# The first mixture in 72 blocks of 256 slots with streamed, stationary weights and rows that carry their ticket; the context router's sums in quarters

**Profile.** One profiled execution on the slowest core, in us unless ns is written; L12 is line 12 of the kernel. 1 busy time (PEld: TensorE's weight loads), 2 busy tenths in 40 slices (PEclk: granted clock), 3 DMA queues, 4 the chain that ended last, 5 costly groups with the idle time before them and its releaser, 6 DMA issues. The chain is left out here.

```text
span 2529.0 us, 47635 instructions
## 1 busy us (share of the span) xinstructions
PE 1997.3 (79%) x15352; PEld 1364.8 (54%) x15353; DVE 1273.0 (50%) x4266; ACT 1070.1 (42%) x1943; POOL 765.3 (30%) x836
## 2 busy tenths in 40 slices
PE   6999996999996986777069999998564699993840
PEld 3776774777775774555046666665333455551530
DVE  4666664666666974565232222222797333431128
ACT  2555553555552543333023333333676345441213
POOL 0000000000000111666535555554122034444642
PEclk9999998999998987777579999999777789886875
DMA  3111111111101203342111111110210322200225
GB/s 127 39 37 30 35 27 44 48 41 46 41 17 61 65 30 110 60 87 39 19 25 37 37 36 37 36 36 24 76 47 16 107 51 83 76 18 17 68 85 155
DMA packets 135774, 131.15 MB, mean 52 GB/s; under 512 B 79338, under 2 KB 89049, under 8 KB 135418
## 3 DMA queue, kind: packets, MB, share of 16 engines
q1 hardware_dynamic: 114428, 105.56, 15.5%
q0 software_dynamic: 18944, 20.13, 3.0%
q10 hardware_dynamic: 2304, 4.20, 0.4%
HBM read 61.71 MB, written 36.59 MB: 39 GB/s over the span
## 5 line engine op out<-in xcount | busy, mean ns | idle before, releaser
L2042 DVE COPY gated_y<-psum 128x128 f32<-128x128 f32 x136 | 39.7, 292 | 344.7 <-PE psum L1993 344.7
L2024 ACT ACTIVATE gated_hT<-psum 128x512 f32<-128x512 f32 x136 | 81.2, 597 | 292.1 <-PE psum L1983 292.1
L1941 POOL DMA_INDIRECT first_out<-gated_y,gated_ticket x136 | 138.4, 1018 | 158.6 <-DVE gated_y L2042 128.0
L1543 POOL DMA_INDIRECT second_in<-second_ticket,second_index x128 | 124.7, 974 | 146.6 <-DVE second_index L1533 106.4
L1977 PE MATMUL psum<-first_e_wg,gated_xT 128*128 x272 | 150.1, 634 | 15.3 <-ACT gated_xT L2016 7.5
L1934 POOL DMA_INDIRECT gated_xs<-first_rows,gated_ticket x136 | 138.7, 1020 | 72.3 <-issue 42.5
L1543 POOL DMA_INDIRECT first_in<-first_ticket,first_index x128 | 129.1, 1009 | 94.5 <-DVE first_index L1533 55.0
L1993 PE MATMUL psum<-first_e_wd,gated_hT 128*128 x1088 | 144.7, 276 | 0.9 <-DVE gated_y L2042 0.6
L1978 PE MATMUL psum<-first_e_wu,gated_xT 128*128 x272 | 139.8, 596 | 0.0
L244 POOL TENSOR_TENSOR rotary_norm_rstd<-rotary_norm_var,half 128x4 f32<-128x4 f32 x16 | 16.2, 1010 | 387.2 <-DVE rotary_norm_var L207 387.2
L1993 PEld LDWEIGHTS psum<-first_e_wd,gated_hT 128*128 128x128 f32 x1088 | 132.1, 192 | 1.9 <-issue 1.5
(11 more groups left out here) (417 smaller groups left out, 5028.2 us busy)
## 6 DMA issues: line engine op xcount, KB each, us to landing
first_rows<-X SPq DMA_DIRECT2D x16, 512.0 KB
recurrence_picks_rows<-first_out SPq DMA_DIRECT2D x16, 512.0 KB, 3.8
returned<-context_zeros SPq DMA_DIRECT2D x16, 512.0 KB, 5.9
last_rows<-returned SPq DMA_DIRECT2D x16, 512.0 KB, 4.4
strided_cT<-in_ctx_last SPq DMA_DIRECT2D x16, 320.0 KB, 3.3
rotary_xs<-in_x SPq DMA_DIRECT2D x16, 256.0 KB, 2.7
X<-in_x SPq DMA_DIRECT2D x1, 4096.0 KB, 14.8
rotary_kT<-rotary_k_flat SPq DMA_DIRECT2D x64, 64.0 KB, 1.9
```

What stands on the lines that cost most here:

```text
L1543: pool.indirect_dma_start(array, bass.IndirectOffsetOnAxis(ap=self.index[q][j][:, k, t:t + 1].bitcast(U32), axis=0), self.ticket[q][j][:, ...
L1941: pool.indirect_dma_start(returned, bass.IndirectOffsetOnAxis(ap=ticket[u % UNROLL][:, :].bitcast(U32), axis=0), y[u % 2][:, :], None, bou ...
L2024: act.activation(hT[(u - 1) % 2][:, :, :].rearrange("p k q -> p (k q)"), turn_bank[(u - 1) % 2], ACT.Copy)\
```

**Old kernel.**

| | before |
|---|---|
| median of 3 executions | 2531.16 us (2528.29 to 2535.82) |
| the profiled execution, its time and its span | 2530.78 us, span 2529.0 us |
| TensorE busy, products / weight loads | 1997.3 us (79%) / 1364.8 us |
| VectorE, ScalarE, GpSimd busy | 1273.0, 1070.1, 765.3 us |
| bytes moved by DMA, mean rate, rate of the busiest 1/40 of the span | 131.15 MB, 52 GB/s, 155 GB/s |
| gated experts, ticketed scatter of rows (line 1941) | x136, mean 1018 ns |
| gated experts, gather of rows (line 1934) | x136, mean 1020 ns |

**Task.**

```python
# second sublayer, its last part
ff = jax.nn.relu(x @ ffn_w1 + ffn_b1) @ ffn_w2 + ffn_b2        # hidden 512
x = _layer_norm(x + ff, ln3_g, ln3_b)

# third sublayer: 8 experts, top 2, hidden 512, no capacity
logits = flat_x @ Wr
top_vals, top_idx = jax.lax.top_k(logits, TOP_K)
rw = jax.nn.softmax(top_vals.astype(jnp.float32), axis=-1)
combine = jnp.sum(rw[..., None] * jax.nn.one_hot(top_idx, NUM_EXPERTS), axis=1)
g = jnp.einsum('nc,ech->neh', flat_x, Wg)
u = jnp.einsum('nc,ech->neh', flat_x, Wu)
h = jax.nn.silu(g) * u
eo = jnp.einsum('neh,ehc->nec', h, Wd) * DEPTH_SCALE
out = jnp.einsum('ne,nec->nc', combine, eo)

# sixth sublayer: its router has a hidden layer of 512, then 8 sums a row
logits = jax.nn.relu(x @ rw1 + rb1) @ rw2 + rb2
vals, ids = jax.lax.top_k(logits, K)                           # K = 2, then experts with capacity 512
```

**Change tried.** The lists of the first mixture now hold rows of 129 words: 128 features and the ticket. GpSimd scatters them (a row once for each pick, so ScalarE makes a second copy), and the table of rows and the gather are gone. The plan cuts blocks of 256 slots, 72 in all, and SyncE writes 256 blank rows behind the end of each expert's list, at an address read from the counts. The weights of a block's expert (three tiles of 256 KB) are streamed from DRAM through rings of three. The gate and up weights are the stationary operand, so the hidden tile comes out already turned. In the context stage the projections and weightings of values go by HALVES (0, 2, 1, 3, 4, 6, 5, 7), so that the half of the array changes with each product; the router's four sums go to four quarters of the partitions, with weights padded from 8 to 32 columns, and a matrix of zeros and ones (`g_add`) adds the quarters when the sums are turned. The second router still sends 4-byte tickets.

The diff, cut; of the gated experts only the new lines are shown, the old ones stand above.

```diff
-REGION = B * S + P
-NBLK = 2 * B * S // P + E
+BLOCK = 2 * P
+REGION = B * S + BLOCK
+NBLK = 2 * B * S // BLOCK + E
+DW = D + 1
...
+        HALVES = sorted(range(BG), key=v_col)
...
-                        for b in range(BG):
+                        for b in (range(BG) if strided else HALVES):
...
-                    for e in (1, 0):
-                        for j in range(2):
-                            g = 2 * G + j
-                            pe.wait_ge(share_copied, g + 1)
-                            pe.wait_ge(v_ready, g + 1)
-                            if e == 0 and again(G):
-                                pe.wait_ge(router.placed, g - 1)
-                            for c in range(BG):
-                                t, b = divmod(c, 2)
-                                if t % 2 == e:
-                                    rows = slice(v_row(c), v_row(c) + S)
-                                    i = pe.matmul(bank(j, HEADS[e])[:, v_col(c) * S:(v_col(c) + 1) * S],
-                                                  v[q][j][rows, v_col(c), :], shareT[j][rows, t // 2, S * b:S * (b + 1)],
-                                                  start=True, stop=True, skip_group_check=True)
-                            if e == 0:
-                                i.then_inc(weighted, 1)
+                    for j in range(2):
+                        g = 2 * G + j
+                        pe.wait_ge(share_copied, g + 1)
+                        pe.wait_ge(v_ready, g + 1)
+                        if again(G):
+                            pe.wait_ge(router.placed, g - 1)
+                        for c in HALVES:
+                            t, b = divmod(c, 2)
+                            rows = slice(v_row(c), v_row(c) + S)
+                            i = pe.matmul(bank(j, HEADS[t % 2])[:, v_col(c) * S:(v_col(c) + 1) * S],
+                                          v[q][j][rows, v_col(c), :], shareT[j][rows, t // 2, S * b:S * (b + 1)],
+                                          start=True, stop=True, skip_group_check=True)
+                        i.then_inc(weighted, 1)
...
+        if self.carry:
+            self.sent_rows = [[[sb(f"rows{k}{q}{j}", [P, TG, DW]) for j in range(2)] for q in range(2)] for k in range(2)]
+        else:
+            self.rows = [[sb(f"rows{q}{j}", [P, GC]) for j in range(2)] for q in range(2)]
+            self.ticket = [[sb(f"ticket{q}{j}", [P, 2 * TG], I32) for j in range(2)] for q in range(2)]
...
-            i = pe.matmul(bank[0:E, :], self.w2[:, k, :], self.h[j][:, k, :], start=k == 0, stop=k == HB - 1)
+            i = pe.matmul(bank[QC * k:QC * (k + 1), :], self.w2[:, k, :], self.h[j][:, k, :], start=True, stop=True,
+                          skip_group_check=True)
         i.then_inc(self.sums_done, 1)
...
-                i = pe.matmul(to, self.sums[j][:, t * P:(t + 1) * P], self.core.ident[0:E, 0:E], start=True, stop=True,
+                i = pe.matmul(to, self.sums[j][:, t * P:(t + 1) * P], self.add[:, :], start=True, stop=True,
...
+                what = self.sent_rows[k][q][j][:, t, :] if self.carry else self.ticket[q][j][:, k * TG + t:k * TG + t + 1]
                 pool.indirect_dma_start(array, bass.IndirectOffsetOnAxis(ap=self.index[q][j][:, k, t:t + 1].bitcast(U32), axis=0),
-                                        self.ticket[q][j][:, c:c + 1], None, **bounds).then_inc(self.sent[q][j], 16)
+                                        what, None, **bounds).then_inc(self.sent[q][j], 16)
...
+                        first, second = (router.sent_rows[k][last[1]] for k in range(2))
                         for j in range(2):
-                            outer[j].on_scalar(act, G, res[j], router.rows[last[1]][j])
+                            if pair_exists(last[0] - 1):
+                                router.wait_sent(act, last[0], last[1], j)
+                            outer[j].on_scalar_tiles(act, G, res[j], first[j])
+                        for j in range(2):
+                            act.wait_ge(outer[j].applied, G + 1)
+                            act.activation(second[j][:, :, 0:D], first[j][:, :, 0:D], ACT.Copy)\
+                               .then_inc(router.copied_rows, 1)
                         for j in range(2):
                             router.copy(act, 2 * G + j, j, route_bank(j))
                         for j in range(2):
-                            act.wait_ge(outer[j].applied, G + 1)
-                            act.activation(core.X[:, group(2 * G + j)], router.rows[last[1]][j][:, :], ACT.Copy).then_inc(kept, 1)
+                            act.activation(core.X[:, group(2 * G + j)].rearrange("p (t d) -> p t d", d=D), first[j][:, :, 0:D],
+                                           ACT.Copy)
...
+                sp.wait_ge(tail_ready, 1)
+                for e in range(E):
+                    count = sp.value_load(counts[0:1, e:e + 1], min_val=0, max_val=B * S)
+                    sp.dma_start(dispatched[bass.ds(count + e * R, BLOCK), :].rearrange("(t p) d -> p t d", p=P), tail[:, :, :])\
+                      .then_inc(closed, 16)
+                sp.wait_ge(closed, 16 * E)
...
+        def turn(G, u, ring):
+
+            return UNROLL // ring * G + u // ring + 1
 
         with nc.Block() as block:
             @block.sync
             def _(sp):
                 def body(G):
                     for u in range(UNROLL):
+                        b, i = UNROLL * G + u, u % RING
+                        row = sp.value_load(plan["block_row"][0:1, bass.ds(b, 1)], min_val=0, max_val=E * REGION - BLOCK)
+                        e = sp.value_load(plan["block_expert"][0:1, bass.ds(b, 1)], min_val=0, max_val=E - 1)
+                        at = sp.snap(e * HID)
                         if again(G):
+                            sp.wait_ge(stored[u % 2], 32 * turn(G - 1, u, 2))
+                            sp.sem_inc(storing, 1)
+                        sp.dma_start(xs[u][:, :, :], dispatched[bass.ds(row, BLOCK), :].rearrange("(t p) d -> p t d", p=P))\
+                          .then_inc(x_loaded[u], 16)
+                        if u >= RING or again(G):
+                            sp.wait_ge(up_done, 2 * (b - RING + 1))
+                            sp.sem_inc(storing, 1)
+                        sp.dma_start(wg[i][:, :], dram["e_wg"][:, bass.ds(at, HID)]).then_inc(w_loaded[i], 16)
+                        sp.dma_start(wu[i][:, :], dram["e_wu"][:, bass.ds(at, HID)]).then_inc(w_loaded[i], 16)
+                        if u >= RING or again(G):
+                            sp.wait_ge(out_done, 2 * (b - RING + 1))
+                            sp.sem_inc(storing, 1)
+                        sp.dma_start(wd[i][:, :, :].rearrange("p k d -> p (k d)"), dram["e_wd"][:, bass.ds(at, HID)])\
+                          .then_inc(wd_loaded[i], 16)
 
                 bodies(sp, body)
 
             @block.gpsimd
             def _(pool):
                 def give_back(G, u):
+                    for t in range(2):
+                        pool.wait_ge(y_ready, 2 * (UNROLL * G + u) + t + 1)
+                        pool.sem_inc(storing, 1)
+                        pool.indirect_dma_start(returned,
+                                                bass.IndirectOffsetOnAxis(ap=xs[u][:, t, D:DW].bitcast(U32), axis=0),
+                                                y[u % 2][:, t, :], None, bounds_check=returned.shape[0] - 1,
+                                                oob_is_err=False).then_inc(stored[u % 2], 16)
 
                 def body(G):
+                    for u in range(UNROLL):
+                        give_back(G, u)
+
                 bodies(pool, body)
                 for j in range(2):
+                    pool.wait_ge(stored[j], 32 * NBLK // 2)
 
             @block.tensor
             def _(pe):
                 def turn_x(G, u):
+                    if u == UNROLL:
+                        G, u = G + 1, 0
                     b = UNROLL * G + u
+                    pe.wait_ge(x_loaded[u], 16 * (G + 1))
                     if not is_zero(b):
                         pe.wait_ge(x_copied, b)
+                    for t in range(2):
+                        i = pe.transpose(x_bank[:, t * P:(t + 1) * P], xs[u][:, t, 0:D], core.ident[:, :])
+                    i.then_inc(x_turned, 1)
+
+                def products(G, u, m):
+                    b, i = UNROLL * G + u, u % RING
+                    if m == 0:
+                        pe.wait_ge(x_copied, b + 1)
+                        pe.wait_ge(w_loaded[i], 32 * turn(G, u, RING))
+                    if not is_zero(b):
+                        pe.wait_ge(h_ready, 2 * b + m - 1)
+                    for bank, w, done in ((gate_bank(m), wg[i], gate_done), (up_bank(m), wu[i], up_done)):
+                        for k in range(2):
+                            col = (2 * m + k) * P
+                            r = pe.matmul(bank[:, k * BLOCK:(k + 1) * BLOCK], w[:, col:col + P], xT[u % 2][:, :], start=True,
```

(128 more changed lines are left out.)

176 lines of the change are left out of this document (38 added, 138 removed).

**Forecast.** TensorE was taken to set the pace in the gated experts and to be nearly full in the context stage. Sum: 2531 - 53 - 5 - 23 - 8 + 8 = 2450 us, range 2408 to 2495.

**After the run.** The kernel now needs 4.9% less time.

The changed kernel takes 2408.3 us (median of 4, 2405.36 to 2409.91) against 2531.11 us before: ratio 0.9512, 95% interval 0.9494 to 0.9529, a gain of about 123 us where 81 were forecast. The time lies at the lower bound of the forecast range, which was 2408 us.

The account below looks back on a forecast made before the run.

Parts of the forecast that it names:

- the block of 256 slots with the edges of its loop: Gated experts: 72 blocks at about 5.7 us make 410 us; with 15 us of edges, about 53 us saved.
- the router's sums in quarters: Context router's four sums, 56.3 us in 128 instructions: quarters take off 40%, about 23 us.
- turns of the hidden tile: Gated experts: turning the hidden tile takes 0.44 us per block of 128; a block of 256 drops two turns (0.88 us).
- order of the halves: Context stage: the new order of the halves may give 8 us.
- loss in the feed-forward stage: Feed-forward stage, where GpSimd's sends delay the norms: wider rows and ScalarE's second copy cost about 8 us.
- strongest case for a slower kernel: Gated experts: transfers sustain only 120 GB/s, a block takes 8.6 us, kernel about 2660 us; slower overall given 0.08.
- Plan and start: First mixture: planning on half the entries and a start without ticket and gather save some 5 us.

**Why the prediction was right in its direction and too small in its size.**

The kernel became 123 us faster (2531.1 to 2408.3 us), where 81 were forecast, because TensorE, which sets the pace in both stages that the change touches most, has less to do there. The gated experts give 76 us and the context stage 46 us. The forecast mechanisms were there; two terms of its sum were too small: the block of 256 slots with the edges of its loop (53 us for the experts, 76 measured), and the router's sums in quarters (23 us, 41 measured).

**The turns of the hidden tile were the largest single part, as forecast.** The prediction took 0.44 us a block of 128 for them. With stationary weights alone put into the old kernel, blocks of 128 kept, the time fell by 53 us (ratio 0.9793), and the stretch of results in the experts from 463.6 to 411.2 us. That is somewhat less than 136 x 0.44 = 59 us.

**The term of the block was mis-sized.** The prediction gave a block of 256 slots 5.7 us and 15 us to the edges of the loop. The block took 5.46 us, and the edges nothing: 71 x 5.46 us is the whole 387.7 us between the first result and the last. These two come to 0.24 x 72 + 15 = 32 us. The miss was 23, since the forecast subtracted from the whole stage of about 480 us, start and drain included. What it overlooked were waits: over the stretch of results TensorE was busy 446.0 of 463.6 us before, 395.8 of 411.2 us with stationary weights alone, and 386.8 of 387.7 us in the changed kernel. So of the 23.5 us that the block of 256 gives beyond the stationary weights 14.5 are waits that are gone, and 9.0 busy time, though 72 blocks of 256 hold 1024 slots more than 136 of 128. With stationary weights alone most of the waits stood ahead of the gate product (4.9 us for ScalarE's copy of the turned rows, 4.3 us in which nothing that the profile shows was waited for), and 2.9 us were for the gathered rows. Which part of the change ended them (the longer block, the missing gather, fewer loads of addresses) was not separated.

**The term of the router's sums was mis-sized most for its size.** The prediction took 40% off 56.3 us, 23 us, without working that share out; the only price beside it was a factor of 1.87 from products on two halves (118 and 63 ns). Four products on four quarters of the array ran at the same time: 15.4 us, a factor of 3.66. With the sums put back into the same 8 partitions the kernel took 2448.75 us, 40 us more, so all of the difference of the busy times (40.9 us) is on the path. One pair of groups in the context stage shows it, before and after, both at a granted clock of 1.00:

```profile
2138.80 7.03 PE L1398 MATMUL psum<-second_h,second_w 128*8 128x512 f32 x16
```

```profile
2072.85 1.92 PE L1407 MATMUL psum<-second_h,second_w 128*32 128x512 f32 x16
```

The Trainium skill, page "TensorE: Matmul & The Clock Gate", section "Part 3: Packing small matmuls", lists 2.38x for three column tiles of 32 with 512 columns and says that products on different tiles start nearly together. The factor of 3.66 for four tiles here agrees with it in kind.

**The order of the halves was forecast at 8 us, and no run separates its worth from nothing.** With the old order put back into the changed kernel the time was 2411.87 us against 2408.3, with ratios to the kernel before of 0.9529 and 0.9512 whose intervals overlap. The new order does halve what an instruction of the weightings costs, at either level of the clock. The old order took 2.00 us for 16 instructions at a granted clock of 1.00 (kernel before), and 3.64 us at 0.50 (changed kernel with the old order put back):

```profile
2150.76 2.00 PE L1033 MATMUL psum<-context_shareT,context_v 64*128 64x64 f32 x16
```

```profile
1988.78 3.64 PE L1037 MATMUL psum<-context_shareT,context_v 64*128 64x64 f32 x16 [0.63 <-DVE second_index L1551]
```

The new one took as long for 32, at 1.00 and at 0.50 (changed kernel):

```profile
1913.28 2.00 PE L1035 MATMUL psum<-context_shareT,context_v 64*128 64x64 f32 x32
...
2082.38 3.68 PE L1035 MATMUL psum<-context_shareT,context_v 64*128 64x64 f32 x32 [2.58 <-DVE second_index L1548]
```

That is 125 against 62 ns, and 228 against 115 ns. Two things stand against that. The old order did the odd tiles ahead of the wait for VectorE's places of the second router, and the new one has the wait ahead of everything: 17.9 us in all, 2.3 to 2.8 us in seven of the eight pairs of groups. And these seven pairs ran at 0.50, where six of eight began at 1.00 in the kernel before; that the wait brings the lower clock is not shown, as the old order in the changed kernel had halves of pairs at 0.50 behind waits of 0.2 and 0.6 us.

The same section of the skill says that a weight load overlaps running products only when it goes to other rows of the array. The halving, when the row half changes each time, agrees with it. The experts do not: there the weights fill all 128 rows, and instructions of 128 columns with new weights each took 111 ns against 216 ns for 256 columns, so the loads were hidden on the same rows as well, and the measurement decides.

**The loss in the feed-forward stage came as forecast, 5.6 us for 8, from one of the two causes named.** The copy of the rows for the second pick stood on ScalarE ahead of the copy that the router waits for. With the copy moved behind it, the stage up to the start of the plan took 296.9 us, where four traces with the copy ahead have 302.5 to 303.7 and the kernel before has 297.4. The kernel's time was 2399.6 us, about 8 us less, with intervals that just meet. The wider rows cost GpSimd nothing (974 against 972 ns a send).

**The strongest case for a slower kernel did not come.** The prediction feared that the 180 GB/s of streamed weights and rows could not be sustained. It was: the experts moved 191 GB/s at a DMA share of 0.64. With nearly all weight transfers left out the ratio to the kernel before was 0.951 against 0.9512.

**Plan and start** saved 6.6 us where 5 were forecast. All errors but the one on the halves lay on the same side: 23 us in the experts, 18 in the sums, 2 each in the feed-forward stage and the start. That the time came out at the end of the range (2408 us) is the sum of these, and not a case that the prediction had worked out.

**What to carry to other kernels.**

Where TensorE is full, ask which operand should be stationary: if the product comes out in the layout that the next one needs, the turns between them go, and the weight loads of float32 instructions of 128 columns stayed hidden here (111 ns each). Narrow products (8 to 32 output rows) belong in different quarters of PSUM's partitions, even if they must be added up later; price them by the number of tiles at work (four gave 3.66 here), and not by what two halves gave. When a loop is reordered to fill the array, look at which wait moves ahead of it: a semaphore that guarded half of the work can come to guard all of it. And before two traces are compared by the length of a stage, compare the granted clock in it: the same code took 315.0 us in the context stage at 0.81 and 321.0 us at 0.79.

**What the runs showed of the hardware.**

Sixteen instructions of 512 columns on quarters of the array took 1.92 us, where sixteen on the same partitions took 7.03 us, both float32 and at a granted clock of 1.00. Products on 64 rows of the array cost half as much when the row half changed with each as when runs of them used the same half, at 1.00 (62 and 125 ns an instruction) and at 0.50 (115 and 228 ns). Fed with 191 GB/s of weights and rows, a TensorE busy without a gap lost nothing against 49 GB/s (63.00 of 63.00 us busy in both windows, at a granted clock of 1.00, which is 2.4 GHz). A scatter of 128 pieces costs GpSimd the same for 4 bytes as for 516 each (972 and 974 ns).
